# LayerNorm's inverse root by log and exp on ScalarE with hand-loaded tables; the query's first rest on GpSimd

### Which function is being tuned?

```python
xn = _layernorm(x)                     # (x - mean) / sqrt(var + 1e-5), x is (2, 1024, 256)
Q = xn @ Wq.T; K = xn @ Wk.T; V = xn @ Wv.T    # 32 query heads, 8 key/value heads, D = 8
Q, K = rope(Q), rope(K)
probs = softmax(Q K^T / sqrt(D)); attn = (probs V) @ Wo.T
# FFN on the same xn: shared SwiGLU (256 wide) + 8 experts (128 wide), top 2 of softmax(xn @ router_w)
return x + attn + ffn
```

### What was edited?

The root becomes `Ln` and then `Exp` with scale -0.5 on ScalarE, and the reciprocal on VectorE goes. Two table sets are loaded by hand: one at the start, in place of a small `Sqrt`, and one ahead of the query's second part; the small `Exp` goes. The query's first rest is made by GpSimd, and no longer by VectorE. One `round_weights` on ScalarE comes after the spreads are kept.

```diff
@@ GpSimd
+            pool.wait_ge(part1, 1)
+            pool.tensor_tensor(rope_b[:, 0, :], rope_a[:, 0, :], parts[:, 0, 0, :], ALU.subtract).then_inc(q_rest, 1)
             pool.wait_ge(part2[0], 1)
             pool.tensor_tensor(parts[:, 0, 2, :], rope_b[:, 0, :], parts[:, 0, 1, :], ALU.subtract).then_inc(part3[0], 1)
             router()
@@ ScalarE
-                act.activation(ln[:, 1, sl], mv[:, sl, 1], ACT.Sqrt, bias=small[:, 3:4]).then_inc(root_ready, 1)
+                act.activation(ln[:, 1, sl], mv[:, sl, 1], ACT.Ln, bias=small[:, 3:4]).then_inc(log_ready, 1)
+                act.wait_ge(log_ready, n + 1)
+                act.activation(ln[:, 2, sl], ln[:, 1, sl], ACT.Exp, scale=-0.5).then_inc(root_ready, 1)
...
             def second_part(r):
-                act.wait_ge(rest1, r + 1)
+                act.wait_ge(q_rest, 1)
...
-            act.activation(small[:, 1:2], small[:, 0:1], ACT.Sqrt)
+            act.preload_act_table_set("natural_log_exp_and_others")
             root(0)
             normalise_odd(0)
             keep_turned(0)
             root(1)
-            act.activation(small[:, 2:3], small[:, 0:1], ACT.Exp)
             normalise_odd(1)
...
             act.activation(ident_bf[:, :], ident[:, :], ACT.Copy).then_inc(ident_kept, 1)
+            act.preload_act_table_set("exp_and_others")
             second_part(0)
...
             keep_gate_up(0)
-            for m in range(PLAIN, PLAIN + 2):
-                round_weights(m)
+            round_weights(PLAIN)
...
-            for m in range(PLAIN + 2, PLAIN + 5):
+            for m in range(PLAIN + 1, PLAIN + 5):
                 round_weights(m)
@@ VectorE
-                link(nc.vector.reciprocal(ln[:, 2, sl], ln[:, 1, sl]))
...
             rope(0)
             top_of_logits()
-            first_rest(0)
             invert_sum()
             rope(1)
             first_part()
-            first_rest(1)
+            first_rest()
```

More of the change, by code:

```diff
@@ L191, in ffn_attention @@
         x_in = [sem(f"x_in{c}") for c in range(CHUNKS)]
+        log_ready = sem("log_ready")
         ones_set, ident_made = sem("ones_set"), sem("ident_made")
@@ L202, in ffn_attention @@
         q_ready, k_ready, qk_read, rope_sum = sem("q_ready"), sem("k_ready"), sem("qk_read"), sem("rope_sum")
-        part1, rest1, part2, part3 = sem("part1"), sem("rest1"), [sem("q_part2"), sem("k_part2")], [sem("q_part3"), sem("k_part3")]
+        part1, q_rest, k_rest, part2, part3 = sem("part1"), sem("q_rest"), sem("k_rest"), [sem("q_part2"), sem("k_part2")], [sem("q_part3"), sem("k_part3")]
         stored = [sem("q_stored"), sem("k_stored")]
@@ L670, in second_part, with first_rest @@
             def second_part():
-                dve.wait_ge(rest1, 2)
+                dve.wait_ge(k_rest, 1)
                 nc.vector.tensor_copy(parts[:, 1, 1, :], rope_b[:, 1, :]).then_inc(part2[1], 1)
[L674 to L677, removed]
+            def first_rest():
+                dve.wait_ge(part1, 2)
+                nc.vector.tensor_tensor(rope_b[:, 1, :], rope_a[:, 1, :], parts[:, 1, 0, :], ALU.subtract
+                                        ).then_inc(k_rest, 1)
             def third_part():
```

### What does the profiler show before the change?

One profiled execution on the slowest core, in us unless ns is written; L12 is line 12 of the kernel. 1 busy time (PEld: TensorE's weight loads), 2 busy tenths in 40 slices (PEclk: granted clock), 3 DMA queues, 4 the chain that ended last, 5 costly groups with the idle time before them and its releaser, 6 DMA issues.

```text
span 127.2 us, 2989 instructions; the slowest of 8 cores (126.6 to 127.2 us)
## 1 busy us (share of the span) xinstructions
PE 119.6 (94%) x1144; PEld 60.1 (47%) x1144; DVE 103.8 (82%) x154; ACT 94.2 (74%) x184; POOL 69.0 (54%) x109
## 2 busy tenths in 40 slices
PE   5979999799989999999999999999999999999990
PEld 1348687377666554233323232424333233348990
DVE  6598897899997999999899899889889952447262
ACT  4038876845467767999999999999899999990000
POOL 7501468894699499699697194089949120000000
PEclk9999999999999999999999999999999999999999
DMA  4999999650078970010010001012010010012002
GB/s 105 185 326 292 307 327 375 197 90 8 5 330 212 244 278 16 0 41 5 0 41 0 5 1 41 5 41 82 3 46 0 0 41 5 26 44 80 20 1 82
DMA packets 9597, 12.42 MB, mean 98 GB/s; under 512 B 1120, under 2 KB 6896, under 8 KB 9328
## 3 DMA queue, kind: packets, MB, share of 16 engines
q1 hardware_dynamic: 9584, 12.24, 31.6%
HBM read 9.35 MB, written 2.89 MB: 96 GB/s over the span
## 4 chain that ended last, share of the span: by engine, by line
PE 63%; DVE 22%; DMA 5%; ACT 4%; issue 2%; ACTq 1%; SPq 1%; DVEq 0%
PE psum L954 23%; PE psum L927 14%; DVE unit_max L729 12%; PE psum L901 10%; PE psum L977 6%; PE psum L939 5%; DMA res<-x 5%; ACT probs L582 2%; PE psum L911 2%; DVE rope_a L662 1%; PE psum L914 1%; DVE rope_b L676 1%; PE psum L961 1%; DVE rope_a L657 1%; ACTq L124 1%
## 5 line engine op out<-in xcount | busy, mean ns | idle before, releaser
L729 DVE TENSOR_REDUCE unit_max<-psum 128x2 f32<-128x1024 f32 (+1 forms) x74 | 75.2, 1072 | 4.6 <-PE psum L901 4.1
L582 ACT ACTIVATE probs<-psum 128x512 f32<-128x512 f32 (+1 forms) x119 | 65.5, 641 | 2.3 <-PE psum L927 2.1
L954 PE MATMUL psum<-probs,v_aug 128*32 128x256 f32 x512 | 37.2, 388 | 0.1
L901 PE MATMUL psum<-k_stack,q_stack 51*128 51x512 bf16 x128 | 25.2, 381 | 0.6 <-ACT gu L549 0.6
L927 PE MATMUL psum<-q_stack,k_stack 51*128 51x512 bf16 x128 | 24.6, 384 | 0.5 <-DVE unit_max L729 0.4
L954 PEld LDWEIGHTS psum<-probs,v_aug 128*32 128x32 f32 x512 | 11.9, 108 | 17.2 <-ACT probs L582 6.5
L927 PEld LDWEIGHTS psum<-q_stack,k_stack 51*128 51x128 bf16 x128 | 6.4, 93 | 19.3 <-ACT probs L582 8.5
L424 POOL CAST neg_parts<-neg_max 128x8 bf16<-128x8 f32 x8 | 1.8, 219 | 20.1 <-DVE neg_max L736 20.1
L901 PEld LDWEIGHTS psum<-k_stack,q_stack 51*128 51x128 bf16 x128 | 7.8, 93 | 9.9 <-issue 3.4
L548 ACT ACTIVATE gate<-psum 128x256 f32<-128x256 f32 x10 | 3.8, 384 | 8.9 <-PE psum L939 8.1
L939 PE MATMUL psum<-x_high,w_gu_high 128*128 128x256 f32 x32 | 9.7, 304 | 0.7 <-ACT gu L549 0.6
(11 more groups left out here) (107 smaller groups left out, 148.4 us busy)
## 6 DMA issues: line engine op xcount, KB each, us to landing
gu<-wgu SPq DMA_DIRECT2D x10, 256.0 KB, 9.0
w_dn<-wdn SPq DMA_DIRECT2D x1, 1280.0 KB, 7.7
res<-x SPq DMA_DIRECT2D x4, 256.0 KB, 4.2
xn<-weights_by_expert SPq DMA_DIRECT2D x1, 1024.0 KB, 5.1
heads_out<-heads SPq DMA_DIRECT2D x8, 128.0 KB, 1.9
q_stack<-q_stacks SPq DMA_DIRECT2D x6, 96.0 KB, 3.9
k_stack<-k_stacks SPq DMA_DIRECT2D x12, 48.0 KB, 3.3
spread_all<-spread SPq DMA_DIRECT2D x1, 384.5 KB, 9.0
```

The lines of the kernel that those rows point to most:

```text
L582: act.activation(probs[:, i % PSLOTS, part * BLK:(part + n) * BLK], psum[:, bank:bank + n, :].rearrange("p b n -> p (b n)"), ACT.Exp, scal ...
L729: nc.vector.tensor_reduce(unit_max[:, g % 2, a * OT + qt, part:part + n, kh], psum[:, bank:bank + n, :], AX.X, ALU.max).then_inc(max_done, 1)
L901: last = nc.tensor.matmul(pb((PLACE["max", m] + e) % RING), q_stack[rows, p, t, a, qt * P:(qt + 1) * P], k_stack[rows, p, kh * BLK:(kh + 1 ...
L954: last = nc.tensor.matmul(pb(COLLECT)[h * VW:(h + 1) * VW, 0:OWN], v_aug[:, v // 2 * 2 + e, kt, :], probs[:, i % PSLOTS, h * OWN:(h + 1) * ...
```

### What were the times without the change?

| what | us |
|---|---|
| median of 3 runs (lowest, highest) | 129.12 (129.03, 129.22) |
| the profiled execution: its time, its span | 129.19, 127.2 |
| busy in the span: TensorE, VectorE, ScalarE, GpSimd | 119.6, 103.8, 94.2, 69.0 |
| first maxima matmul of the chain of waits | starts 22.75 |
| first maxima reduction on VectorE | starts 23.14 |
| longest wait of the key's spread matmuls, for VectorE's last part | 0.4 |

### What was predicted before the run?

VectorE's list was taken to set the pace up to the first maxima, then to reduce them without a gap. Terms +0.05 - 0.35 - 0.3 + 0.65 made about +0.05 us, giving 129.15 us, range 128.7 to 129.6.

### Faster or slower?

Run time stayed within half a per cent, up by 0.41%.

The changed kernel took 129.58 us (median of 13 runs, 129.34 to 129.95), the kernel before 129.08 us beside it. The ratio is 1.0041, 95% interval 1.0028 to 1.0054: slower by 0.5 us. The profiled execution took 129.92 us, with a span of 128.1 us on its slowest core, core 0.

The account below looks back on a forecast made before the run.

Parts of the forecast that it names:

- The inverse root costs net 0 to +0.1 us: Inverse root before the key's projection: exponential adds 0.20 to 0.30 us, reciprocal's 0.19 us and its start go; net 0 to +0.1.
- Without the table load, odd tiles start 0.3 us sooner and the key's projection perhaps 0.15: LayerNorm stretch on ScalarE: with the table load gone, odd tiles start some 0.3 us sooner, key's projection perhaps 0.15.
- At most 0.35 us is gained at the key rotation: VectorE's key rotation: started at 16.44 us, operand at 16.25, or 16.1 after the change; gain at most 0.35 us.
- The subtraction escapes, worth 0.3, and the cast and the rest are held, 0.5 to 0.8: VectorE's key parts: subtraction escapes GpSimd's rest, worth 0.3 us; cast and key's rest held until 19.15, costing 0.5 to 0.8.
- A shift of the start reaches the end nearly whole: From the first maxima on: VectorE reduces without a gap, so a shift of that start should reach the end nearly whole.
- The rival that the cast isn't held: VectorE's key cast: not held by GpSimd, key parts end 0.4 us sooner, giving 128.7 us; faster side's chance 0.30.

### Why the prediction missed

The changed kernel took 0.5 us more than the one before (ratio 1.0041). The forecast was 129.15 us, from a sum of about +0.05 us, and a time within 0.2% of the one before was held likeliest. That GpSimd would hold VectorE was foreseen; how much of the key operations' time that takes was put too low, and a gain was counted whole that many cores do not have.

The main cause is the hold. Query and key are each split in three parts by a cast, a rest (a subtraction), a cast and a rest. GpSimd's second rest of the query reads SBUF for 1.16 us, and a VectorE addition, subtraction or cast of SBUF operands that is issued meanwhile ends only some 0.28 us after it. Call the time from the start of VectorE's key rotation to the end of its last key part the key stretch. Before, GpSimd's rest started 0.55 us after the rotation on most cores, and only its last 0.4 us fell on the first subtraction. Now it starts 1.1 to 1.9 us after it. Set against that start, over the cores of the kernel before, the changed kernel and the variants, the key stretch goes like this:

| start of GpSimd's rest after the key rotation | 0.30 | 0.42 | 0.55 | 0.79 | 0.86 | 1.11 | 1.24 | 1.31 | 1.35 to 1.57 | 1.71 to 1.89 |
|---|---|---|---|---|---|---|---|---|---|---|
| key stretch, us | 4.55 | 4.67 | 4.79 | 5.03 | 5.11 | 5.35 | 5.48 | 5.55 | 5.49 to 5.50 | 5.37 to 5.38 |
| what is held | none | 1st subtraction | same | same | same | same | same | same | the addition | the cast |

Each 0.1 us later costs 0.1 us, up to a full hold of 1.0; later still, the first operation escapes and the next is held nearly as long. With that rest cut to 8 of 512 columns and all else of the change in place, the stretch fell from 5.4 to 5.5 us to 4.6, and the mean span of cores at full clock (a mean granted clock above 0.996) was 0.09 us under the kernel before. On the same chip two variants that kept the hold were 0.54 and 0.91 us over it, and the changed kernel, on another chip, 0.48. That is what shows the hold to be the cause at full clock.

Point by point:

- "The inverse root costs net 0 to +0.1 us": right. Log and exp, 0.30 and 0.21 us, release VectorE within 0.02 us of where square root and reciprocal did. With the rest on VectorE and the table load late, the log and exp alone moved the full-clock spans by +0.04 us.
- "Without the table load, odd tiles start 0.3 us sooner and the key's projection perhaps 0.15": larger where it holds, 0.27 us (the projection starts 5.08 us after the statistics' aggregation, before 5.35). But it holds only where LayerNorm sets the pace. On several cores TensorE waits for the query and key weights, 0.60 us on the slowest core of the changed kernel; the key's projection then follows the query's by 4.95 us in both kernels. The forecast had no term for this.
- "At most 0.35 us is gained at the key rotation": it was counted whole. On cores paced by LayerNorm the rotation does start 0.31 us sooner (7.16 us after that aggregation, 7.47 before). But the operand was read as ready at 16.25 us, and in no profile does the rotation start sooner than 2.07 us after the projection's start, which is 16.39; it started at 16.44. So freeing VectorE alone would give 0.05 us; the rest is the earlier projection, and counts only where VectorE is free by then: with the first rest on VectorE the rotation stayed at 7.48 us after the aggregation. On cores that wait for the weights, at the projection plus 2.07 us in both kernels, the gain is 0. The slowest core of the changed kernel is one of these.
- "The subtraction escapes, worth 0.3, and the cast and the rest are held, 0.5 to 0.8": this is the step that failed, by its size; with the gain of 0.35 above it makes up the miss. The old hold was worth 0.24 us (0.66 against 0.42). The new one costs 0.8 to 1.0, net 0.6 to 0.7 in the stretch (4.79 to between 5.36 and 5.50) where net 0.35 was forecast. On four of the eight profiled cores it went as forecast, subtraction and addition escaping and the cast held, and even there the stretch grew by 0.58: 0.82 for the new hold, less 0.24. GpSimd's rest was placed at 18.0 to 19.15 us; it fell at 18.2 to 19.6 on the slowest core, and there held the addition, not the cast. On a core where LayerNorm sets the pace, -0.31 and +0.59 make about +0.27 us at the first reduction. On one that waits for the weights nothing is gained at the rotation, and where it had no hold before, the hold is all new: the stretch of core 7 went from 4.55 to 5.50.
- "A shift of the start reaches the end nearly whole": right for the loss. From the first reduction to the end of the span the median core took 104.0 us before and 103.9 after.
- The rival that the cast isn't held is refuted: it took 1.27 us where an unheld one took 0.43 to 0.51.

Two parts of the change each bring the hold alone. GpSimd's first rest takes 1.16 us against VectorE's 0.69; put alone into the kernel before, it cost 0.40 us at full clock. The table load of 1.28 us in front of the query's second part, with the first rest on VectorE, cost 0.91, as VectorE then also reached the key rotation no sooner than before (on cores paced by LayerNorm, 7.48 us after the aggregation). Moving only the load behind the second part left +0.54: the rest came sooner and met the first subtraction instead on most cores. The Trainium skill, page "ScalarE: Activation LUTs", section "Table sets: the hidden batching unit", states that log and exp can share one loaded set; the trace agrees, with no load between the two. The loads themselves did not get fewer: the changed kernel still shows two, one moved from the LayerNorm, where ScalarE had odd tiles to scale, into the query's parts.

What stays open: with the rest on VectorE and the early load, the hold makes 0.7 us on a core paced by LayerNorm and 0.85 on one that waits for the weights, and the mean was +0.91 +- 0.06; the remainder is not explained. Where TensorE's granted clock falls to 0.81 from about 17.5 us to 22 us or later, less is lost by a hold: on the four cores with that dip in every execution of these kernels, the kernel with only the load moved differed from the one before by +0.05 us (+0.54 at full clock), with a key stretch just as long, and the one with the rest cut to 8 columns by -0.10. In the profiles of those cores (4 to 7) the first reduction comes 9.40 to 9.62 us after the key's projection with the hold and 9.21 to 9.28 without it. No profile of the kernel before shows the dip, so how its cores lose that time stays open. It wasn't tried to start GpSimd's second rest after VectorE's key parts.

### What carries over to other kernels?

Moving an operation from VectorE to GpSimd does not only cost GpSimd's longer time. Each large GpSimd operation on SBUF is a block of time in which VectorE's SBUF-to-SBUF operations may stand still, so draw both engines' operations by start time, and ask which VectorE operation is issued within each block; a shift of 0.76 us turned a loss of 0.24 us into one of 1.0. Price a gain on every core: what paces a stage on one (LayerNorm) need not on another (a weight's arrival), and the slowest core sets the time.

### What did the runs show of the hardware?

- The exclusion goes both ways: where VectorE's subtraction or addition was issued just ahead, GpSimd's rest took up to 1.45 us instead of 1.16. A cast from float32 to bfloat16 with one SBUF input is held as well (1.27 us against 0.43 to 0.51). So is a short GpSimd subtraction of the router that was issued after VectorE's key rest (0.83 us on core 2 of the changed kernel, 0.46 in the kernel before).
- A ScalarE table load took 1.28 us, loaded by hand or not, and the next operation began 0.02 us after it.
- A lowered clock came to pairs of cores (0 and 1, or 2 and 3) in some executions: 0.81 from about 17.5 to 32 us in the profiles of the variants. In the kernel before the spans of such cores, at a mean clock of 0.978, were about 1.2 us longer (128.2 against 127.0), more than twice what the change costs.
